# Second attention of a two-layer gated cross-attention kernel: softmax with bias and accumulated sums in eight exponentials

### Which function is being tuned?

```python
def _L1_xattn_ref(hidden_states, cross_attention_states, attention_mask, ...):
    q = (hidden_states @ q_proj_w.T).reshape(B, Q, NUM_HEADS, HEAD_DIM).transpose(0, 2, 1, 3)
    k = (cross_attention_states @ k_proj_w.T)...
    v = (cross_attention_states @ v_proj_w.T)...
    q = rmsnorm(q, q_norm_w)
    k = rmsnorm(jnp.repeat(k, n_rep, axis=1), k_norm_w)
    scores = jnp.einsum('bhqd,bhkd->bhqk', q, k) * scale + attention_mask
    attn = jax.nn.softmax(scores.astype(jnp.float32), axis=-1).astype(q.dtype)
    out = jnp.einsum('bhqk,bhkd->bhqd', attn, v)
    return out @ o_proj_w.T
...
x = x + jnp.tanh(g_xattn[0]) * _L0_xattn_ref(_layernorm(x), ctx_4096, ...)
x = x + jnp.tanh(g_ffn[0]) * _L0_ffn_ref(_layernorm(x), ...)
x = x + jnp.tanh(g_xattn[1]) * _L1_xattn_ref(_layernorm(x), ctx_4096, mask, ...)
x = x + jnp.tanh(g_ffn[1]) * _L1_ffn_ref(_layernorm(x), ...)
```

### Which lines change?

ScalarE's exponential gets the negated maximum as a bias and accumulates the sum of its output. Bias and sum are one number for each partition and operation, so there are eight operations of 64 columns instead of one of 512. VectorE's subtraction and its sum are gone; the reciprocal waits for all eight.

```diff
--- before.py
+++ after.py
@@ -238,8 +238,8 @@
         b_q, b_qhi, b_qlo, b_qsq = sem("b_q"), sem("b_q_hi"), sem("b_q_lo"), sem("b_q_squared")
         b_sqT, b_ss, b_var, b_rms = sem("b_q_sq_transposed"), sem("b_q_ss"), sem("b_q_var"), sem("b_q_rms")
         b_s, b_cross, b_add, b_log, b_mask = sem("b_scores"), sem("b_q_k_lo"), sem("b_added"), sem("b_logit"), sem("b_masked")
-        b_max, b_sub, b_exp = sem("b_max"), sem("b_sub"), sem("b_exp")
-        b_sum, b_rec, b_norm = sem("b_sum"), sem("b_recip"), sem("b_norm")
+        b_max, b_exp = sem("b_max"), sem("b_exp")
+        b_rec, b_norm = sem("b_recip"), sem("b_norm")
         b_t, b_thi, b_tlo = sem("b_pT"), sem("b_pT_hi"), sem("b_pT_lo")
         b_w, b_whi, b_wlo = sem("b_vw"), sem("b_vw_hi"), sem("b_vw_lo")
         b_o, b_acc = sem("b_out"), sem("b_acc")
@@ -1349,8 +1349,10 @@
                           ACT.Copy).then_inc(b_cross, 1)
 
         def ac_exp1(ac, j, i):
-            ac.wait_ge(b_sub, j * UNITS1 + i + 1)
-            ac.activation(prob1[:, :, :], logit[:, :, :], ACT.Exp).then_inc(b_exp, 1)
+            ac.wait_ge(b_max, j * UNITS1 + i + 1)
+            for a in range(TB * GH1):
+                ac.activation(prob1[:, a, :], logit[:, a, :], ACT.Exp, bias=mx1[:, a:a + 1],
+                              accum_out=sum1[:, a:a + 1]).then_inc(b_exp, 1)
 
         def v1_copies(t, src):
 
@@ -1497,17 +1499,10 @@
         def ve_log_max(ve, j, i):
             n = j * UNITS1 + i + 1
             ve.wait_ge(b_mask, n)
-            ve.tensor_reduce(mx1[:, :], logit[:, :, :], AX_X, ALU.max).then_inc(b_max, 1)
-
-        def ve_log_sub(ve, j, i):
-            ve.wait_ge(b_max, j * UNITS1 + i + 1)
-            ve.tensor_tensor(logit[:, :, :], logit[:, :, :], wide(mx1[:, :], CTX), ALU.subtract).then_inc(b_sub, 1)
+            ve.tensor_reduce(mx1[:, :], logit[:, :, :], AX_X, ALU.max, negate=True).then_inc(b_max, 1)
 
         def ve_rec1(ve, j, i):
-            n = j * UNITS1 + i + 1
-            ve.wait_ge(b_exp, n)
-            ve.tensor_reduce(sum1[:, :], prob1[:, :, :], AX_X, ALU.add).then_inc(b_sum, 1)
-            ve.wait_ge(b_sum, n)
+            ve.wait_ge(b_exp, (j * UNITS1 + i + 1) * TB * GH1)
             ve.reciprocal(rinv1[:, :], sum1[:, :]).then_inc(b_rec, 1)
 
         def ve_vw(ve, j, n, h):
@@ -1564,7 +1559,6 @@
                 ve_kv1(ve, 2 * i - 2, j + 1)
             if next1:
                 ve_log_max(ve, j, i + 1)
-                ve_log_sub(ve, j, i + 1)
             if next2:
                 ve_q1(ve, j, i + 2, 0)
             if next1:
@@ -1603,7 +1597,6 @@
             ve_log_rms(ve, 0, 0)
             ve_vw(ve, -1, 2, 2)
             ve_log_max(ve, 0, 0)
-            ve_log_sub(ve, 0, 0)
             ve_q1(ve, 0, 1, 1)
             ve_rec1(ve, 0, 0)
             ve_ss(ve, 0, 1, 0)
```

### What does the profiler show before the change?

How to read it: one execution, slowest core, us unless ns; L and a number is a source line. 1 busy time by engine, 2 the same in 40 slices (tenths; PEclk the granted TensorE clock), 3 DMA queues, 4 the chain that set the end, 5 groups by cost and what they waited for, 6 DMA issues and landing times.

```text
span 1671.5 us, 25166 instructions
## 1 busy us (share of the span) xinstructions
PE 1594.3 (95%) x8824; PEld 1349.2 (81%) x8824; DVE 1111.3 (66%) x1878; ACT 792.4 (47%) x1574; POOL 449.1 (27%) x313
## 2 busy tenths in 40 slices
PE   6899999999999999998899997999999999989998
PEld 5788877888788887886688787898898888877887
DVE  5577667775677667777623337888888888874222
ACT  3455444554455445554333334545555554545543
POOL 3021111211111111111344443444544544430000
PEclk9999999999999999999999998999999999999999
DMA  6000100010000000000133331201111110002232
GB/s 184 1 26 26 39 27 27 22 31 26 15 26 26 26 15 25 26 20 7 57 95 95 101 99 47 64 25 50 50 38 38 50 38 25 22 10 60 66 76 82
DMA packets 102479, 74.45 MB, mean 45 GB/s; under 512 B 33904, under 2 KB 89200, under 8 KB 102384
## 3 DMA queue, kind: packets, MB, share of 16 engines
q1 hardware_dynamic: 102384, 73.23, 15.0%
HBM read 71.12 MB, written 2.10 MB: 44 GB/s over the span
## 4 chain that ended last, share of the span: by engine, by line
PE 67%; DVE 14%; issue 10%; POOL 5%; ACT 3%; DMA 0%; DVEq 0%; POOLq 0%; SPq 0%; ACTq 0%
PE bank_a L440 16%; PE bank_s L440 7%; PE bank_s L480 6%; PE bank_o L440 6%; PE bank_o L515 6%; PE bank_b L528 5%; PE bank_t L528 5%; PE bank_t L976 5%; PE bank_t L498 4%; POOL q_rms L1621 2%; DVE vw_lo L1517 2%; PE bank_b L976 1%; PE bank_t L1225 1%; DVE q1T_lo L1465 1%; DVE x_sb L1523 1%
## 5 line engine op out<-in xcount | busy, mean ns | idle before, releaser
L899 POOL TENSOR_TENSOR prob<-prob,ones 128x256 f32<-128x256 f32 x64 | 39.3, 613 | 640.9 <-ACT prob L664 640.9
L664 ACT ACTIVATE prob<-bank_s,nmax 128x320 f32<-128x320 f32 x256 | 132.7, 523 | 127.7 <-DVE nmax L779 127.7
L440 PE MATMUL bank_a<-xT_hi,wq_hi 128*128 128x512 f32 (+1 forms) x512 | 180.3, 352 | 3.6 <-DVE qT_lo L789 2.5
L440 PE MATMUL bank_a<-xT_hi,wq_lo 128*128 128x512 f32 (+1 forms) x512 | 174.2, 340 | 0.0
L440 PE MATMUL bank_a<-xT_lo,wq_hi 128*128 128x512 f32 (+1 forms) x512 | 173.6, 339 | 0.0
L712 ACT ACTIVATE pT_hi<-bank_t 128x512 fp32r<-128x512 f32 x192 | 107.9, 597 | 95.1 <-PE bank_t L498 89.4
L779 DVE TENSOR_REDUCE nmax<-bank_s 128x1 f32<-128x320 f32 x256 | 115.5, 485 | 32.1 <-PE bank_s L480 32.1
L498 PE MATMUL bank_t<-ident,prob 128*128 128x128 f32 x768 | 105.3, 273 | 14.2 <-DVE pT_lo L816 6.9
L498 PEld LDWEIGHTS bank_t<-ident,prob 128*128 128x128 f32 x768 | 91.1, 140 | 32.3 <-issue 12.5
L816 DVE TENSOR_TENSOR pT_lo<-bank_t,pT_hi 128x512 fp32r<-128x512 f32 x128 | 82.4, 685 | 40.4 <-ACT pT_hi L712 40.4
L440 PEld LDWEIGHTS bank_a<-xT_hi,wq_hi 128*128 128x128 f32 x512 | 96.8, 189 | 14.2 <-DVE qT_lo L789 3.5
(11 more groups left out here) (233 smaller groups left out, 4760.7 us busy)
## 6 DMA issues: line engine op xcount, KB each, us to landing
stage<-in_wq SPq DMA_DIRECT2D x16, 512.0 KB, 3.8
stage<-in_wo SPq DMA_DIRECT2D x16, 512.0 KB, 3.3
stage<-in_wq1T SPq DMA_DIRECT2D x16, 512.0 KB, 3.6
stage<-in_wo1T SPq DMA_DIRECT2D x16, 512.0 KB, 3.5
stage<-in_wg0T SPq DMA_DIRECT2D x22, 256.0 KB, 2.9
stage<-in_wu0T SPq DMA_DIRECT2D x22, 256.0 KB, 3.3
stage<-in_wd0T SPq DMA_DIRECT2D x22, 256.0 KB, 3.4
stage<-in_wg1T SPq DMA_DIRECT2D x28, 128.0 KB, 2.3
```

Of the source, the lines that this page charges most:

```text
L440: mm = pe.matmul(out_ap, a(c), b(c), start=first and c == chunks[0] and n == 0, stop=last and c == chunks[-1] and n == len(passes) - 1)
L664: ac.activation(prob[:, i % 2, j, 0:KVL0], bank_s[j % 2][:, 0:KVL0], ACT.Exp, bias=nmax[:, j:j + 1], accum_out=rsum[:, i % 2, j:j + 1]).th ...
```

### How long did it take before?

| | |
|---|---|
| time, median of 3 | 1672.9 us (1671.97 to 1672.9) |
| profiled execution | 1673.6 us, span 1671.5 us |
| TensorE (PE) busy | 1594.3 us, 95% |
| VectorE (DVE) busy | 1111.3 us, 66% |
| ScalarE (ACT) busy | 792.4 us, 47% |
| GpSimd (POOL) busy | 449.1 us, 27% |
| mean granted TensorE clock | 0.992 |

### Faster or slower?

New time over old: 1.0074, so slower.

| | before | after |
|---|---|---|
| time, median | 1672.55 us | 1684.82 us |
| profiled execution, span | 1673.6, 1671.5 us | 1684.36, 1682.5 us |
| VectorE (DVE) busy | 1111.3 us | 1065.0 us |
| ScalarE (ACT) busy | 792.4 us | 855.9 us |

The ratio is 1.0074, 95% interval 1.0056 to 1.0091: slower by 12 us. VectorE lost 46 us of work and ScalarE gained 63.

The account below looks back on a forecast made before the run. TensorE was taken to set the pace, only just: busy 58.39 of 60.50 us a turn. Of the later reciprocals and copies 0.5 us a turn was let reach it, eight turns, 4 us: 1677 us, range 1669 to 1686.

Parts of the forecast that it names:

- ScalarE's own lateness: Second attention: ScalarE's next copies come late by some 0.3 us where a weight copy also stands between.
- The price of the short operations: On ScalarE, exponentials of 64 columns with accumulated sum take 0.31 us each; eight occupy it 2.5 us instead of about 0.55.
- The lengthening of the path: Maximum to reciprocal: 0.45 us later where ScalarE stood waiting for the subtraction, about 1.2 us where busy with its copies.
- That VectorE's relief turns into waiting: VectorE loses 44 us of busy time, but its in-order queue still waits at the reciprocal for the exponentials.
- What of it reaches the end: VectorE's 8.4 idle us a turn swallow most of the delay; 0.5 us a turn reaches TensorE, 4 us over eight turns.
- The other side: Short operations take 0.2 us each, reciprocal 0.5 us earlier in half the units, TensorE's waits shrink 0.6 us a turn: 1668; chance faster 0.14.

### Why the kernel became slower, and what of the prediction held

**The main cause.** The reciprocal of the softmax's sum comes later, and VectorE's queue runs in order. Eight exponentials of 64 columns with their accumulator reads last 2.67 us. They replace a subtraction, one exponential of 512 columns and a sum that took 2.1 us together, so that the reciprocal starts 3.5 to 4.05 us after the maximum did instead of 2.83 to 3.27. Call that time the path. Freed of 46 us of work, VectorE spent them and more standing before the reciprocal, 57.5 us between 1060 and 1480 us, with everything behind it in the queue late. TensorE's transposes, too, waited 10.1 us for the probabilities in that stretch instead of 4.8. One turn of the loop (one key/value head, with four units of one batch each, numbered 1 to 4 below) took 61.44 us instead of 60.29.

These runs show that it is the path. The bias alone, with eight exponentials and VectorE's sum, so with no accumulation but the same path of 3.5 to 4.0 us, took 1682.6 us, though ScalarE was free 0.7 us sooner in each unit. The kernel before with four spare exponentials in each unit took 1673.5, as before: in units 2 and 4 ScalarE was as late as after the change, to within 0.1 us, or later, the path stayed at 3.27 and 2.83 us, and neither unit lost more than 0.05 us. The kernel before with its sum and reciprocal put two operations later in VectorE's queue, nothing added on any engine and a path of 4.0 to 4.9 us, took 1689.2. Four exponentials of 128 columns instead of eight, which leave out that each head has a maximum and a sum of its own, with a path of 2.4 us in units 2 and 4 and 2.9 in the others, took 1663.8, 8 below the kernel before on the same chip (1671.7).

**The smaller cause.** In unit 1 of each turn 0.22 of the 1.15 us come from ScalarE's own lateness: its copy `q1T_hi`, with a weight copy ahead of it, comes 0.49 us later, and VectorE waits for it. Six spare exponentials in the kernel before, which make it 0.54 us later but leave the path as it was, lengthen that unit by 0.24 us. The bias alone, which lengthens the path there by 1.20 us but leaves the copy in time, does not lengthen it. Over eight turns this is about 2 of the 12 us.

**The time.** Said: 1677 us, 4 more than before, in a range of 1669 to 1686. Measured: 1684.8, 12 more. The direction came as said and the time lies in the range, but near its upper end: the width of the range covers it, not the sum, which was a third of what came.

**The price of the short operations: right within 8%.** Said: 0.31 us each and 2.5 us for eight, from accumulated exponentials of 320 columns in the first attention and 0.83 ns a column. Measured: 0.333 and 2.67 us. The 0.83 ns were said to come from the lengths at 320 and 512 columns, but those (0.53 and 0.63 us) give 0.5 ns, and with it 0.39 us each and 3.1 for eight. The runs bear out the value and not its derivation: 0.84 ns between 64 and 128 columns.

**The lengthening of the path: right in sum.** Said: 0.45 us where ScalarE had waited for the subtraction, 1.2 us where it was busy itself. Measured: 0.24 and 0.69 us in units 2 and 4, which are of the first kind (in unit 2 the subtraction had been stretched to 1.14 us beside a GpSimd operation), 1.22 us in units 1 and 3, of the second kind. That is 3.37 us a turn against 3.3.

**That VectorE's relief turns into waiting: right.** Its busy time in a turn fell from 51.9 to 46.0 us, and the turn grew.

**What of it reaches the end: the step that failed in its size.** The prediction let 0.5 us a turn through, 4 us in all, because VectorE was idle 8.4 us a turn. It was 1.15 us a turn, and 12 us in all. The idle time was an average over the turn and did not lie where all four delays fall. In units 1 and 3 VectorE stood 1.25 to 1.3 us before its next `q1T_lo`, waiting for ScalarE's copy; there a delay of 1.22 us was swallowed, and what is left, 0.22 and 0.02 us, is in unit 1 the late copy. In units 2 and 4 it went from the maximum to `q_var`, from which the next unit's norm is made, without a stop, and 0.24 and 0.67 us went through unchanged. That the loss is larger still than eight turns of 1.15 us (9.2) comes from the ends, which were not counted: of the 10.8 us by which the last maximum is further from the first (463.8 to 474.7 us) 1.9 fall in the first two units, where the pipeline fills, and 1.4 more follow behind the last maximum.

**ScalarE's own lateness: right in its place, too small in its size.** The prediction let it count only where a weight copy stands between, with 0.3 us. That is unit 1, where the copy came 0.49 us later and 0.22 reached the next unit. Elsewhere it is small, but close: six spare exponentials, which in units 2 and 4 start behind the subtraction and so make the copy of `vw` 0.6 to 1.0 us later than in the changed kernel, cost 0.73 and 0.72 us there, and that kernel took 1683.4 us. With the reciprocal moved behind two operations that do not need it, the changed kernel took 1678.3 us and the turn 60.60: a good part of the loss came back, VectorE's stall in unit 4 fell from 2.11 to 0.63 us, and waits of 0.28 and 0.32 us for ScalarE's copies took its place. How the rest of that run divides between ScalarE's lateness and the late probabilities stays open; no run here took both away at eight operations.

**The other side.** Slower was held likeliest against operations of 0.2 us each, which would make the reciprocal 0.5 us earlier in half the units and give 1668 us. Four operations in place of eight made it 0.88 us earlier in unit 2 and 0.42 in unit 4, and the time was 1663.8. But nearly all of that, 0.87 of 1.00 us a turn, came from unit 2; in unit 4 the next maximum was only 0.06 us earlier, as VectorE then waited 0.40 us for ScalarE's `q1T_hi`. So a gain of 0.4 us on the path need not pass on, where a loss of 0.69 in the same unit did.

### What carries over to other kernels?

Moving work off an engine pays only if the engine does not then wait, in order, for the result: compare the latency from the last input to the first consumer, not the busy time removed. Idle time swallows a delay only if it lies behind it in the same queue and before the next hand-over, so read it unit by unit from the timeline, not from a share. To tell a longer path from a busier engine, load the engine with work that nobody reads, and match the dose by the start of its next operation, not by the time added, and unit by unit: six spare exponentials matched the changed kernel in units 1 and 3 and were too many in 2 and 4, four were enough for 2 and 4 and too few for 1 and 3. Read as a whole, the run with six would have pointed the wrong way; read by units, the two together part the causes.

### What did the runs show of the hardware?

- Short exponentials with a [128,1] bias cost mostly a fixed price: at 64 columns one every 0.24 us without accumulation and 0.333 with it, at 128 columns 0.39 with it (four in 1.55 us, 1195.57 to 1197.12). From 64 to 128 columns are 0.054 us, that is 0.84 ns a column; the accumulation, with its read of the accumulator, adds 0.09. The expectation of 0.12 us for the unaccumulated form, drawn from operations of 512 and 256 columns (0.50 and 0.28 us), was half of what it took. The Trainium skill, "ScalarE: Activation LUTs", section "What ACT_TABLE_LOAD costs", gives about 280 ns + 0.833 ns a column for an ACTIVATE with a [128,1] pointer as bias, and says that back-to-back ones overlap by about 93 ns. An estimate from these figures is 333 ns for one of 64 columns and a step of 240. The traces agree, with a median duration of 339 ns in the changed kernel and a step of 0.24 us with the bias alone.
- Two VectorE operations whose operands all lie in SBUF were stretched beside GpSimd's splits: the subtraction from 0.69 to 1.14 us in one unit of each turn, and the product with the norm from 0.69 to 2.8 us in three. In the unit where no split ran beside it, that product took 0.69 us. Subtractions from PSUM beside the same splits kept their 0.69 us. The Trainium skill, "SBUF — State Buffer", section "SBUF: two separate sides", tells of a port pair that the two engines lock in turn, for VectorE operations with two SBUF inputs among others; these durations agree. The change took the one stretched subtraction away, 0.45 us, and that is the difference between the 0.24 us by which the reciprocal became later in unit 2 and the 0.69 in unit 4.
